# Hybrid scan, feed-forward and attention block on 8 cores: the even cores' program moved near the branch, new orders for both programs, half the tap row spread on odd cores

**Profile.** One profiled execution on the slowest core, in us unless ns is written; L12 is line 12 of the kernel. 1 busy time (PEld: TensorE's weight loads), 2 busy tenths in 40 slices (PEclk: granted clock), 3 DMA queues, 4 the chain that ended last, 5 costly groups with the idle time before them and its releaser, 6 DMA issues. The chain is left out here.

```text
span 199.6 us, 2909 instructions; the slowest of 8 cores (190.9 to 199.6 us)
## 1 busy us (share of the span) xinstructions
PE 168.2 (84%) x941; PEld 133.7 (67%) x941; DVE 134.7 (67%) x302; ACT 143.0 (72%) x278; POOL 70.1 (35%) x50
## 2 busy tenths in 40 slices
PE   2398999998469999694969989888979998889994
PEld 1347688897446585453856836675959976679993
DVE  0004296898999699999999987857456327845430
ACT  0304595999968983979999655749999665497961
POOL 1005067600387555896558883090000000000000
PEclk9999979999955589999699999988999999699999
DMA  5489400000000000000000000000000000000000
GB/s 101 148 194 315 191 5 0 0 0 3 2 0 0 0 0 0 2 3 0 2 0 0 3 0 0 0 0 3 0 3 3 0 0 0 3 0 0 3 26 30
DMA packets 1978, 5.19 MB, mean 26 GB/s; under 512 B 227, under 2 KB 867, under 8 KB 1956
## 3 DMA queue, kind: packets, MB, share of 16 engines
...
## 5 line engine op out<-in xcount | busy, mean ns | idle before, releaser
L647 ACT ACT_TABLE_LOAD x36 | 46.2, 1283 | 8.0 <-issue 7.4
L566 POOL TENSOR_TENSOR U<-U,cs 128x1024 f32<-128x1024 f32 x16 | 38.3, 2395 | 31.9 <-DVE carried L1093 20.5
L1382 PE MATMUL PS<-front_rounded,pick 96*128 96x256 f32 x64 | 20.2, 409 | 10.4 <-ACT cs L759 5.3
L749 ACT ACTIVATE A<-front,a_neg 128x256 f32<-128x256 f32 x64 | 26.8, 496 | 0.1
L1382 PE MATMUL PS<-U,M 128*128 128x512 f32 x48 | 26.5, 664 | 0.0
L1382 PE MATMUL PS<-fb,WH 128*128 128x256 f32 x160 | 24.0, 301 | 1.7 <-DVE fb L1158 0.8
L1382 PEld LDWEIGHTS PS<-front_rounded,pick 96*128 96x128 f32 x64 | 12.4, 229 | 19.3 <-issue 18.9
L1382 PE MATMUL PS<-fa,WH 128*128 128x256 f32 x160 | 22.8, 289 | 1.8 <-DVE fa L1158 0.8
L1382 PEld LDWEIGHTS PS<-fb,WH 128*128 128x128 f32 x160 | 21.3, 202 | 2.7 <-DVE fb L1158 0.9
L1382 PEld LDWEIGHTS PS<-fa,WH 128*128 128x128 f32 x160 | 20.0, 189 | 3.8 <-DVE fa L1158 1.4
L1015 DVE TENSOR_TENSOR PS<-front,PS 128x512 f32<-128x512 f32 x32 | 20.7, 691 | 2.4 <-PE PS L1382 2.0
...
## 6 DMA issues: line engine op xcount, KB each, us to landing
...
```

The costliest lines, as they stand in the source:

```text
L566: ended(pool.tensor_tensor(u, u, c, ALU.mult), h)
L647: act.preload_act_table_set({"ln": "natural_log_exp_and_others", "silu": "silu_and_others", "gelu": "gelu_and_others"}[name])
L749: ended(act.activation(A2[:, (MIX[h].before + p) % NA, d, s, :], FRONT[FRONT_OF[h]].dl[:, d, :], ACT.Exp, scale=a_neg[:, d, n:n + 1]), h)
L1382: return te.matmul(out, w, x, start=start, stop=stop, **kw)
```

**Old kernel.**

| | us |
|---|---|
| median of 3 runs (lowest, highest) | 199.84 (198.87, 201.57) |
| the profiled execution's own time | 201.43 |
| its span on the slowest core, core 0 | 199.6 |
| spans of the even cores 0, 2, 4, 6 | 199.6, 197.4, 198.4, 197.3 |
| spans of the odd cores 1, 3, 5, 7 | 196.6, 190.9, 196.8, 196.0 |

**Reference program.**

```python
def _layernorm(x, axis=-1, eps=1e-05): ...

# x: (4, 1024, 128) float32
# layer 1: selective scan, D_INNER 256, D_STATE 16, D_CONV 4, DT_RANK 8
xz = x @ W_in
x_b, z = jnp.split(xz, 2, axis=-1)
xpad = jnp.pad(x_b, ((0, 0), (D_CONV - 1, 0), (0, 0)))
xc = conv_b
for k in range(D_CONV):
    xc = xc + xpad[:, k:k + Tlen, :] * conv_w[:, k]
xc = _silu(xc)
proj = xc @ W_xproj          # delta_raw (8), B_in (16), C_in (16)
delta = jax.nn.softplus(delta_raw @ W_dt + b_dt)
A_bar = jnp.exp(delta[..., None] * A)
Bx = delta[..., None] * B_in[:, :, None, :] * xc[..., None]
h = a_t * h + bx_t           # for each of the 1024 steps
y_t = jnp.einsum('bds,bs->bd', h, c_t) + D_param * xc_t
y = jnp.swapaxes(ys, 0, 1) * _silu(z)
return y @ W_out
...
# layers 2 and 4: feed-forward, 128 -> 512, ternary weights
h = jax.nn.silu(_tlin(x, w1_w, w1_s)) * _tlin(x, w2_w, w2_s)
h = jax.nn.gelu(_tlin(h, h1_w, h1_s), approximate=False)
h = jax.nn.gelu(_tlin(h, h2_w, h2_s), approximate=False)
return _tlin(h, w3_w, w3_s)
...
# layer 3: attention among the first 16 tokens of each sequence only,
# 16 heads of 8, up to three rounds
for it in range(MAX_IT): ...
...
x = x + mamba(_layernorm(x)); x = x + ffn(_layernorm(x))
x = x + attn(_layernorm(x)); x = x + ffn(_layernorm(x))
```

**Modification.** The odd program is cut in two: the first units of each engine (27 for TensorE, 7 for ScalarE, 28 for VectorE, 10 for GpSimd) form a body called near, laid right behind the branch; then comes the whole even program, and then the rest of the odd program, to which the near body ends in a branch. Before, the whole odd program lay right behind the branch and the even program behind that. On odd cores `C.taps` spreads 512 values in place of 1,024 in one product, those of the one tile that uses WC, and `C.conv` forms these alone. The orders of all engines in both programs are new (even cores begin with the taps and have `C.warm2` in place of `C.warm6` ahead, for example), and dummy products (`C.warm10k`, k products without use) stand at more places behind the gates of `warm`, in the even program among the units of A and B. In odd cores one `C.warm103` stands ahead of `B.sum`. The diff, with the long orders cut to their beginnings:

```diff
--- before.py
+++ after.py
 FIRST = {
 "pe":
-C.warm6 S.cent C.taps S.var S.px1 S.px0 S.pz1 M.cent S.pz0 S.xp M.var S.dt1 S.dt0 S.B M.px1 M.px0 M.pz1 C.warm4 M.pz0 C.warm2
-M.xp C.warm6 M.dt1 M.dt0 C.warm1 C.warm4 N.px1 S.C N.px0 N.pz1 N.xp A.B0 A.C0 S.sum A.B1 N.pz0 A.C1 A.B2 S.out A.C2 A.B3 A.C3
-A.sum0 A.B4 S.fm0 N.dt1 N.dt0 A.C4 S.fv0 A.sum1 A.B5 A.C5 C.warm107 C.count A.B6 A.sum2 S.gp1 S.vp0 S.gp0 A.C6 S.vp1 A.sum3 A.B7
-A.C7 A.sum4 B.B0 C.warm104 B.C0 A.sum5 B.B1 S.gp3 S.gp2 A.sum6 B.C1 S.vp3 A.sum7 S.vp2 B.B2 B.C2 S.h0 B.B3 C.warm102 B.C3 A.out
-B.B4 B.sum0 S.h2 S.h3 B.C4 B.B5 B.sum1 B.C5 S.hh0 B.sum2 B.B6 B.sum3 B.C6 S.hh3 S.hh2 A.fm0 B.B7 S.dn0 A.fv0 T.co B.sum4 T.vo
 ...
+C.taps C.warm2 S.cent S.var M.cent S.px1 S.pz1 S.px0 M.var S.pz0 S.xp C.warm1 S.dt0 S.dt1 S.C S.B M.px0 M.px1 M.pz0 M.pz1 M.xp
+M.dt0 M.dt1 N.px0 N.px1 N.pz0 N.pz1 N.xp A.C0 A.B0 S.sum A.B1 A.C1 A.B2 A.C2 S.out A.B3 A.sum0 A.sum1 A.C3 S.fm0 N.dt1 N.dt0
+A.B4 S.fv0 C.count A.C4 A.sum2 A.B5 A.sum3 A.C5 C.warm101 A.B6 C.warm104 A.C6 C.warm101 A.B7 S.vp0 S.gp0 S.vp1 S.gp1 C.warm104
+A.C7 S.gp2 S.vp2 A.sum4 B.B0 A.sum5 C.warm101 B.C0 S.vp3 S.gp3 B.B1 A.sum6 C.warm103 B.C1 A.sum7 B.B2 C.warm103 B.C2 C.warm101
+B.B3 C.warm103 S.h0 A.out S.h2 B.C3 S.h3 B.B4 B.sum0 B.C4 B.sum1 B.B5 B.sum2 B.sum3 B.C5 S.hh0 B.B6 B.C6 S.hh3 B.B7 A.fm0 S.hh2
+A.fv0 S.dn0 B.C7 B.sum4 T.co T.vo B.sum5 T.ci B.sum6 T.vi B.sum7 A.vp1 A.gp1 T.k T.v T.q A.gp0 A.vp0 T.kk T.vv A.gp3 A.vp3 A.gp2
+A.vp2 T.ck B.out T.vk B.fm0 T.vit T.qq0 B.fv0 T.rep T.cq0 T.vq0 B.vp0 B.vp1 B.gp1 B.gp0 T.logit0 B.vp3 A.h0 T.pt0 B.vp2 T.att0
 ...
 "dve":
-C.pick C.aneg C.conv S.norm C.wh0 S.bhi S.bdr S.blo C.wh1 C.wh2 M.norm S.re1 S.re0 S.dl S.dx S.sd0 C.wh3 S.sd1 S.su1 M.bdr M.bhi
-M.blo S.su0 S.ss0 S.ss1 M.dl S.sg1 S.sg0 M.dx N.bhi A.u0 C.some A.scan0 S.y1 A.u1 A.keep0 S.y0 A.scan1 S.yz A.keep1 A.u2 N.blo
 ...
+C.pick C.conv C.aneg S.norm C.wh0 S.bhi S.bdr S.blo S.re0 S.re1 C.wh1 S.dl C.wh2 M.norm S.dx C.wh3 S.sd0 S.sd1 S.su1 M.bdr M.bhi
+M.blo S.su0 S.ss1 S.ss0 M.dl S.sg0 S.sg1 N.bhi M.dx A.u0 A.scan0 A.keep0 S.y0 A.u1 S.y1 A.scan1 C.some S.yz A.keep1 A.u2 N.blo
 ...
 "pool":
-S.pad C.wl0 M.hist C.wl1 C.wl3 C.wl2 S.cut A.g0 A.g1 A.pa0 A.g2 A.pa2 A.g3 T.bd1 A.g4 A.pa4 A.g5 A.g6 A.pa6 T.qpad A.g7 B.g0
-B.pa0 B.g1 B.g2 B.g3 B.pa2 B.g4 A.ob T.cgroup B.g5 T.bd2 B.pa4 B.g6 B.pa6 B.g7 T.bd0 T.kblk B.ob T.vblk1 T.vblk0
+S.pad T.qpad M.hist T.bd1 T.bd2 T.bd0 C.wl0 C.wl1 T.cgroup C.wl3 S.cut C.wl2 A.g0 A.pa0 A.g1 A.g2 A.pa2 A.g3 A.g4 A.g5 A.pa4
+A.g6 A.pa6 A.g7 B.g0 B.pa0 B.g1 B.g2 B.pa2 B.g3 B.g4 B.pa4 A.ob B.g5 B.g6 B.pa6 B.g7 B.ob T.kblk T.vblk0 T.vblk1
 ...
 SECOND = {
 "pe":
-C.taps P.cent M.cent P.var M.var P.xi0 P.xi1 M.hx M.xi1 M.px0 C.warm1 P.xp M.pz0 M.pz1 P.dt0 P.dt1 M.xp P.B1 P.B0 M.dt0 X.B1
-X.B0 X.C0 M.dt1 P.B2 X.C1 X.B2 P.B3 P.B4 X.sum0 X.C2 X.B3 P.B5 X.sum1 X.C3 X.B4 X.C4 X.B5 X.sum2 P.B6 X.C5 X.B6 P.B7 P.B8 X.sum3
-X.C6 X.B7 P.B9 P.B10 X.sum4 X.sum5 X.C7 X.B8 X.C8 X.B9 X.sum6 P.B11 X.sum7 X.B10 X.C9 P.B13 P.B12 X.sum8 X.C10 X.B11 X.B12 X.C11
-X.sum9 P.B14 X.sum10 X.C12 X.B13 P.B15 X.sum11 X.C13 X.B14 X.C14 X.B15 X.sum12 X.C15 X.sum13 C.count X.sum14 B.sum A.sum B.out
 ...
+C.warm2 P.cent C.warm1 C.taps P.var M.cent C.warm1 M.var P.xi0 P.xi1 M.hx M.xi1 M.px0 C.warm1 P.xp M.pz0 P.dt0 M.pz1 P.dt1 M.xp
+P.B1 P.B0 M.dt0 X.B1 X.B0 X.C0 M.dt1 P.B2 X.C1 X.B2 P.B3 P.B4 X.C2 X.B3 P.B6 P.B5 X.sum0 X.C3 X.B4 X.sum1 X.sum2 X.C4 X.B5 X.C5
+X.B6 P.B7 X.B7 X.C6 P.B9 P.B8 X.sum3 X.sum4 X.B8 X.C7 X.sum5 X.C8 X.B9 P.B11 P.B10 X.sum6 P.B13 X.B10 X.C9 P.B12 X.sum7 X.sum8
+X.C10 X.B11 X.C11 X.B12 X.sum9 P.B14 X.sum10 X.C12 X.B13 P.B15 X.sum11 X.C13 X.B14 X.sum12 X.C14 X.B15 X.C15 X.sum13 X.sum14
 ...
+C.warm103 B.sum A.sum C.count B.out A.out B.fm0 A.fm0 B.fv0 A.fv0 B.vp0 B.gp0 B.gp1 B.vp1 A.gp1 A.vp1 A.gp0 A.vp0 B.vp2 B.vp3
 ...
 "act":
-C.aexp P.sq M.sq P.ln P.rs M.ln M.rs P.sx1 P.sx0 M.sx0 M.sx1 M.sz0 M.sz1 P.ab0 P.ab1 P.se M.re0 P.sl X.cc0 M.ab1 M.ab0 M.re1
-M.se M.sl P.E0 X.dec0 P.E1 X.dec1 P.E2 X.dec2 P.E4 P.E3 X.cc1 P.E5 P.E6 C.rest0 X.cc2 C.rest1 X.dec3 C.rest2 X.cc3 C.rest3 P.E7
 ...
+C.aexp P.sq P.ln M.sq P.rs M.ln M.rs P.sx0 P.sx1 M.sx0 M.sx1 M.sz0 P.ab0 M.sz1 P.ab1 P.se M.re0 P.sl M.ab0 M.ab1 M.re1 M.se
+X.cc0 M.sl P.E0 X.dec0 P.E1 X.dec1 P.E2 P.E4 X.dec2 X.dec3 P.E3 P.E6 X.cc1 C.rest0 P.E5 C.rest1 X.cc2 P.E7 X.dec4 C.rest2 X.cc3
 ...
 "dve":
-C.pick C.conv C.aneg P.norm M.norm P.cv0 P.cv4 P.cv1 P.cv5 P.cv2 P.cv6 M.cv4 P.cv7 P.cv3 M.cv5 M.cv6 M.cv7 M.ch3 M.ch4 M.ch5
-P.bhi P.bdr P.blo P.re0 P.re1 M.bdr M.bhi M.blo P.dl P.R0 P.dx P.R1 M.dl M.dx X.u0 X.u1 P.acc0 X.scan0 P.acc1 P.acc2 X.scan1
 ...
+C.pick C.aneg C.conv P.norm P.cv0 M.norm P.cv4 P.cv1 P.cv5 P.cv2 P.cv6 P.cv3 P.cv7 M.cv4 M.cv5 M.cv6 M.cv7 M.ch3 M.ch4 P.bdr
+M.ch5 P.bhi P.blo P.re0 P.re1 M.bdr M.bhi M.blo P.dl P.R0 P.dx P.R1 M.dl M.dx X.u1 X.u0 P.acc0 X.scan0 P.acc1 P.acc2 X.scan1
 ...
 "pool":
-P.zero M.hist C.wh0 C.wl0 C.wh2 C.wh1 C.wh3 C.wl1 C.wl3 C.wl2 P.V0 P.V1 P.V2 X.g0 P.V3 X.g1 P.V6 X.g2 P.V4 P.V5 P.V8 X.g3 X.g4
 ...
+P.zero M.hist C.wh0 C.wl0 C.wh1 C.wh2 C.wh3 C.wl2 C.wl3 C.wl1 P.V0 P.V1 P.V2 P.V4 P.V3 X.g0 X.g1 X.g2 P.V6 P.V5 X.g4 X.g3 P.V8
 ...
@@ -163,6 +163,18 @@
 
     def of(self, piece):
         return self.sems[piece]
+
+
+NEAR = {"pe": 27, "act": 7, "dve": 28, "pool": 10}
+
+
+def near_part(engine):
+
+    return SECOND[engine].split()[:NEAR[engine]]
+
+
+def far_part(engine):
+    return SECOND[engine].split()[NEAR[engine]:]
 
 
 def run(order, units):
@@ -431,15 +443,20 @@
 
         ROLES = Role(True), Role(False)
 
-        def by_role(e, k, common, first, second):
+        def by_role(e, k, common, first, near, second):
 
             e.wait_ge(role_in, 16)
             is_first = e.to_reg(e.value_load(role_sb[0:1, 0:1]))
             common()
-            e.br_eq(is_first, 0, on_true=f"second_{k}", on_false=f"first_{k}")
-            for name, program in (("second", second), ("first", first)):
-                with nc.body(f"{name}_{k}", valid_engines=[e.engine]):
-                    e.sem_inc(arrived, 1)
+            e.br_eq(is_first, 0, on_true=f"near_{k}", on_false=f"__if_{k}_true")
+            with nc.body(f"near_{k}", valid_engines=[e.engine]):
+                e.sem_inc(arrived, 1)
+                near()
+                e.br(f"__if_{k}_false")
+            for half, program in (("true", first), ("false", second)):
+                with nc.body(f"__if_{k}_{half}", valid_engines=[e.engine]):
+                    if program is first:
+                        e.sem_inc(arrived, 1)
                     program()
                     e.br(f"role_{k}_end")
             nc.switch_bb(f"role_{k}_end")
@@ -627,8 +644,9 @@
                     "zero": zero, "V": V_, "g": g if R.first else own_g,
                     "ob": ob, "sd": sd, "cut": cut, "qpad": qpad_, "bd": bd, "cgroup": cgroup, "kblk": kblk_, "vblk": vblk_}
 
+            near_units = units(ROLES[1])
             by_role(pool, 1, lambda: run(COMMON["pool"].split(), units(ROLES[0])),
-                    lambda: run(FIRST["pool"].split(), units(ROLES[0])), lambda: run(SECOND["pool"].split(), units(ROLES[1])))
+                    lambda: run(FIRST["pool"].split(), units(ROLES[0])), lambda: run(near_part("pool"), near_units), lambda: run(far_part("pool"), near_units))
 
         @block.scalar
         def _(act):
@@ -866,8 +884,9 @@
                     "E": E_, "dec": dec if R.first else own_dec, "cc": cc if R.first else own_cc, "exps": exps, "fs": fs, "fl": fl, "fr": fr, "si": si, "ge": ge, "gt": gt, "gg": gg,
                     "exp": exp, "abs": abs_} | norms
 
+            near_units = units(ROLES[1])
             by_role(act, 2, lambda: run(COMMON["act"].split(), units(ROLES[0])),
-                    lambda: run(FIRST["act"].split(), units(ROLES[0])), lambda: run(SECOND["act"].split(), units(ROLES[1])))
+                    lambda: run(FIRST["act"].split(), units(ROLES[0])), lambda: run(near_part("act"), near_units), lambda: run(far_part("act"), near_units))
 
         @block.vector
         def _(dve):
@@ -895,6 +914,10 @@
 
                     dve.wait_ge(*E.after("C.taps"))
                     dve.wait_ge(wx_in, 16)
+                    if not R.first:
+                        part = bank(1).rearrange("p (k n) -> p k n", n=P)
+                        ended(dve.tensor_tensor(WC[:, :, 0:P], part, w_in[:, 0:P].unsqueeze(1).broadcast_to([P, DC, P]), ALU.mult), "C")
+                        return
                     wide = PS[:, 1:3, :].rearrange("p a (k n) -> p (a k) n", n=DI)
                     ended(dve.tensor_tensor(WC[:, :, :], wide, w_in[:, :].unsqueeze(1).broadcast_to([P, DC, DI]), ALU.mult), "C")
 
@@ -1366,12 +1389,13 @@
                     "prb": prb, "ptc": ptc, "atc": atc, "qc": qc, "df": df, "ma": ma, "lim": lim, "brk": brk, "kp": kp, "old": old,
                     "sel": sel, "xatt": xatt}
 
+            near_units = units(ROLES[1])
             by_role(dve, 3, lambda: run(COMMON["dve"].split(), units(ROLES[0])),
```

(49 more changed lines are left out.)

43 lines of the change are left out of this document (19 added, 24 removed).

**Outcome.** Run time went up by 7.9%.

| | us |
|---|---|
| changed kernel, median of 4 runs (lowest, highest) | 216.49 (215.14, 217.76) |
| kernel before, beside it, median of 4 runs | 200.7 (198.87, 201.93) |
| ratio, 95% interval | 1.0787 (1.0721 to 1.0853) |
| the profiled execution's own time | 215.14 |
| its spans, even cores 0, 2, 4, 6 | 213.0, 213.3, 212.5, 211.1 |

The account below looks back on a forecast made before the run. The slowest core, an even one, was taken to set the time; 199.8 us less 5 (4 for the jump, 0.5 to 1 for dummy products) gave 194.8 us, range 191.5 to 198.8, with odd cores at 194 to 195.

Parts of the forecast that it names:

- the jump: Start of even cores: a cheap far jump moves tap products from 11.36 to about 4.3 us; 4 us counted as gain.
- the odd cores: Odd cores: halved tap products and earlier prefix centring give 2 us, the midway jump mostly hides; they end at 194 to 195.
- Their jump in the middle: Odd program, midway: if not hidden, engines wait some 4 us in turn, giving 200.5 us; no separate chance stated.
- more dummy products in the middle: Even cores, stretches such as 60 to 70 us at granted clock 0.50: dummies there gain 0.5 to 1 us.
- The first six of them (twelve passes): Even cores' front: twelve warming passes (2.90 us) leave, helping tap products move to about 4.3 us.

**Why the prediction was wrong.**

**What the change cost and what it gave.** The main cause is the new orders of the even cores. With these orders alone put back, and the layout and the odd program left changed, the kernel took 198.0 us where it took 216.49 with them (201.55 and 200.7 us for the kernel before, beside each). On one even core (core 4) the new orders cost 21.0 us (191.5 to 212.5), and the layout had given 6.9 (198.4 to 191.5); on average over the four even cores it is 19.9 and 5.6 us.

**Right: the jump.** The prediction read the 4.6 us by which ScalarE of an even core started later than that of an odd one as the price of the far jump, and said that it would go. The table load went from 7.42 to 2.83 us, the tap products from 11.36 to 3.94. The Trainium skill, "Runtime: NRT & Kernel Launch", section "Instruction fetch mechanics", says that a taken branch to a target outside the fetched pages stalls until the page is there; by that rule, a target behind a short body should cost nothing, and these traces agree. The size was too low: 4 us were counted, and with the old orders the even cores ended 5.6 us earlier on average, 6.9 on core 4.

**Right in the main: the odd cores.** They were put at 194 to 195 us and ended at 190.4 to 193.8 in the profiled execution. The centring of the prefix went from 8.02 to 4.96 us, the tap products from 3.78 to 2.07. Their jump in the middle, named as the strongest way to a slower kernel, was said to hide for the most part in a wait of ScalarE, and it did: ScalarE stood idle 5.25 us, put down to issue, and its first activation behind the jump started 0.9 us later than before (22.79 against 21.87). On VectorE the first product behind the jump started at 36.63 us after a wait of 2.38 for ScalarE, and before at 36.78 after 1.53, so it was no later. By then the delay was made up, on the one odd core read; the jump wasn't tested alone.

**Wrong: the orders were priced at nothing.** The sum for an even core had two terms, the jump and a gain of 0.5 to 1 us from more dummy products in the middle, and none for the new order of some 675 units on four engines. It also read the change of the dummies in one direction only. The diff shows `C.warm107`, `C.warm104` and `C.warm102` becoming nine smaller groups, 13 products becoming 21, and this was counted. It shows as plainly that `C.warm6 C.warm4 C.warm2 C.warm6 C.warm1 C.warm4`, 23 products ahead of the scans, became `C.warm2` and `C.warm1`. The first six of them (twelve passes) were counted as a gain, since they leave the front, and the other seventeen weren't counted. What such products are worth was measured with the orders left as they were: without all 36 dummies the clock of the first stretch fell from 1.00 to 0.84 on core 0 and the even cores ended about 6 us later on average. The place that the new dummies aimed at, 60 to 70 us, did run at 0.84 in place of 0.50, and the low clock stood at 100 to 110 us instead.

**Where the 21 us lie.** The core's span, cut at the end of the first and of the last scan group:

| kernel (core) | to first scans | scans | behind | span |
|---|---|---|---|---|
| before (4) | 49.9 | 67.5 | 81.0 | 198.4 |
| new layout, old even orders (4) | 45.4 | 66.3 | 79.8 | 191.5 |
| changed (4) | 53.8 | 70.6 | 88.1 | 212.5 |
| changed, 39 dummies more behind the scans (0) | 53.8 | 70.6 | 82.1 | 206.5 |
| changed, a few early units of VectorE, ScalarE and GpSimd moved back (0) | 51.8 | 75.8 | 87.2 | 214.8 |
| changed, early dummies back (4) | 53.7 | 72.8 | 87.6 | 214.1 |
| changed, all three (4) | 48.7 | 73.0 | 82.3 | 204.0 |

- Behind the scans, 8.3 us, mostly the clock. The new order leaves TensorE with gaps between the small products of the attention; the granted clock there is 0.88 on average in place of 1.00. Dummy products in these gaps, with every real unit in its new place, brought it to 1.00 and took 6.0 us off the stretch on the core of the table, 4.7 on average over the four even cores. With the old order behind the last scans alone the stretch took 79.6 us again, even behind the new order's slow first part. What the rest is wasn't separated.
- Ahead of the first scans, 8.4 us, two causes that hide each other. VectorE's normalisation of the core's own tokens (`M.norm`) was queued behind a copy that took 3.54 in place of 0.82 us beside GpSimd's work, and two products and two scans of VectorE were stretched in the same way. And TensorE was slow: its broadcasts took 7.04 us for 32 passes and its convolution 5.35 us, where with the old orders 16 passes took 1.97 and the convolution 3.69. Moving `M.norm` and the scans out of GpSimd's way gave 1.2 and 2.0 us on two even cores and cost 0.7 and 0.8 on the two others; putting 18 early dummies back gave 0.1 on one and cost 1.0 on the three others; both together, with the late dummies too, gave 3.3 to 5.1. Neither repair was complete (the two products stayed at 5.04 in place of 2.44 us, and the dummies alone left the convolution at 6.14), so how much each cause is worth isn't known. Of the last 3.3 us on core 4, 1.95 are a wait of VectorE for TensorE that the new order puts ahead of `M.dx`, the product that gates the scans; it shows in the trace and wasn't tested.
- In the scans, 4.3 us, not settled by any experiment, as none that kept the new orders there brought the four even cores' mean down by even 1 us (71.3 us in the changed kernel, 70.8 at the least). The traces show part of it. VectorE is busy 66.84 of the 70.6 us, against 64.01 of 66.3 with the old orders, with nearly the same instructions: 2.8 us more at an engine that hardly rests there. On core 4, 2.2 of them are a single small cast that took 2.35 in place of 0.19 us beside a GpSimd product. The clock has a part too, by comparison of kernels: it is 0.83 here, and with the few early units moved back, at 0.69, the stretch took 75.8 us with VectorE busy 67.0.
